# Input and output norms inside two attention loops, and a residual moved ahead in a third

**Profile.** The page is one execution under the profiler, slowest core; times in us unless marked ns, Lnnn a source line. Parts: engine busy times, 40 slices in busy tenths (PEclk is TensorE's granted clock), DMA queues, the critical chain, the costliest instruction groups (busy, mean ns, idle before and its releaser), DMA issues. The chain is left out here.

```text
span 2813.0 us, 43960 instructions
## 1 busy us (share of the span) xinstructions
PE 2425.7 (86%) x13859; PEld 1566.0 (56%) x13859; DVE 1681.3 (60%) x4441; ACT 1081.0 (38%) x2149; POOL 1081.6 (38%) x1464
## 2 busy tenths in 40 slices
PE   6997899999999878875989976999999999568865
PEld 3775566666666546554447755665555555245323
DVE  6886333333333467775258865477888878732665
ACT  3553222222222145551235542565555655310211
POOL 2333588830000056652433331455555645300331
PEclk9998899999999979995999996999999999655875
DMA  7000000000000030001200000000000000022001
GB/s 190 1 1 1 1 1 1 0 2 0 0 0 0 0 96 2 2 2 28 76 18 2 1 1 1 1 1 1 1 1 1 1 1 1 0 60 60 0 0 30
DMA packets 52015, 41.10 MB, mean 15 GB/s; under 512 B 11744, under 2 KB 42218, under 8 KB 51850
## 3 DMA queue, kind: packets, MB, share of 16 engines
q1 hardware_dynamic: 49698, 37.85, 4.9%
q10 hardware_dynamic: 2112, 1.13, 0.2%
q0 software_dynamic: 48, 0.13, 0.0%
HBM read 36.74 MB, written 2.36 MB: 14 GB/s over the span
## 5 line engine op out<-in xcount | busy, mean ns | idle before, releaser
L1309 DVE TENSOR_TENSOR big_b<-big_b,psum 128x512 f32<-128x512 f32 x256 | 176.0, 687 | 428.0 <-PE psum L1264 379.4
L1284 ACT ACTIVATE big_b<-psum 128x512 f32<-128x512 f32 x256 | 152.9, 597 | 513.9 <-PE psum L1262 513.9
L1253 PEld LDWEIGHTS psum<-big_a,big_b 128*128 128x128 f32 x2048 | 268.6, 192 | 121.5 <-issue 121.5
L1262 PE MATMUL psum<-xnT,big_a 128*128 (+1 forms) x512 | 263.8, 597 | 9.0 <-PEq L1115 9.0
L1253 PE MATMUL psum<-big_a,big_b 128*128 128x128 f32 x2048 | 269.5, 275 | 0.0
L1264 PE MATMUL psum<-xnT,big_a 128*128 (+1 forms) x512 | 262.3, 594 | 0.0
L1981 POOL TENSOR_TENSOR big_a<-big_a 128x512 f32<-128x512 f32 x100 | 128.5, 1285 | 308.0 <-DVE big_a L1961 237.5
L1711 PEld LDWEIGHTS psum<-big_b,big_a 128*128 128x128 f32 x1600 | 208.5, 196 | 66.7 <-issue 63.0
L803 POOL TENSOR_TENSOR big_b<-big_b 128x960 f32<-128x960 f32 x64 | 114.6, 1791 | 284.3 <-DVE big_b L738 284.3
L1711 PE MATMUL psum<-big_b,big_a 128*128 128x128 f32 x1600 | 218.8, 281 | 0.0
L469 POOL TENSOR_TENSOR all_rstd<-all_spread,minus_half 128x4 f32 x40 | 39.9, 1037 | 459.9 <-DVE all_spread L433 459.9
(11 more groups left out here) (359 smaller groups left out, 5057.1 us busy)
## 6 DMA issues: line engine op xcount, KB each, us to landing
big_b<-expert_weights SPq DMA_DIRECT2D x64, 128.0 KB, 3.0
big_a<-kernel_pad SPq DMA_DIRECT2D x8, 1024.0 KB, 9.8
x<-in_x_dram SPq DMA_DIRECT2D x4, 512.0 KB, 9.2
big_a<-in_L_ffn_w_gate_dram SPq DMA_DIRECT2D x1, 2048.0 KB, 8.5
big_a<-in_L_ffn_w_up_dram SPq DMA_DIRECT2D x1, 2048.0 KB, 13.5
out_dram<-x SPq DMA_DIRECT2D x8, 256.0 KB, 2.3
big_a<-in_L_ffn_down_w_dram SPq DMA_DIRECT2D x1, 1536.0 KB, 8.2
big_b<-in_ctx_dram SPq DMA_DIRECT2D x2, 720.0 KB, 12.3
```

The lines of the kernel that those rows point to most:

```text
L1253: ins = pe.matmul(sum_bank[order.index(e) % SUMS][:, j * P:(j + 1) * P], hidden[c % HIDDEN][r, j * P:(j + 1) * P], parts[c][2][r, :], star ...
L1262: pe.matmul(gate_bank[c % 2][:, :], gate, tokens, start=True, stop=True).then_inc(g_made.sem, 1)
L1284: act.activation(acted[c % 2], gate_bank[c % 2][:, :], ACT.Silu).then_inc(silu_ok.sem, 1)
L1309: dve.tensor_tensor(hidden[c % HIDDEN], acted[c % 2], up_bank[c % 2][:, :], ALU.mult).then_inc(h_ok.sem, 1)
```

**Starting point.**

- median of 3 runs: 2817.13 us (2816.19 to 2817.95)
- the profiled execution's own time: 2814.68 us
- its span: 2813.0 us
- busy: TensorE, VectorE, ScalarE, GpSimd: 2425.7 (86%), 1681.3 (60%), 1081.0 (38%), 1081.6 (38%) us
- one power on GpSimd, 128x4, in the first attention: 1.02 us
- probabilities of one tile scaled on GpSimd, 128x960: 1.79 us
- bias of one tile on GpSimd, 128x128: 0.46 us
- four statistics of a group on VectorE: 0.86 us
- four transposes of a group on TensorE, in the first attention: 0.66 us

**Task.**

```python
x = x + tanh(g_xattn[l]) * xattn_l(layernorm(x), ctx)
x = x + tanh(g_ffn[l]) * ffn_l(layernorm(x))

# layers 0 and 2: 8 heads of 64
q, k, v = heads(x @ Wq), heads(ctx @ Wk), heads(ctx @ Wv)
out = merge(softmax(q @ k.T * 64 ** -0.5) @ v) @ Wo + bo
# layer 1: 16 heads of 8, with biases on q, k, v and scores clipped to +-10000
# ffn of layers 0, 1, 2: mixture of 8 experts; it first needs router logits = layernorm(x) @ router
#   (layer 0: two routers, 16 columns; layer 2: a second layernorm with gamma and beta before the router)
```

**Change tried.** In `attention64` the input norm's joins of halves move from VectorE to GpSimd (`scale_and_shift`), and its normalisation from VectorE to ScalarE, as x times rstd plus a shift. The output norm, its transposes and the router product go into the same loop, which runs four iterations longer to drain; the stages `norm_stage` behind both calls are dropped, and in layer 0 `routing` now comes before `later_weights`. In `attention16` the residual of tile m-3 goes ahead of the first half of the clipping.

```diff
+        def scale_and_shift(pool, chain, g, double, done):
+            r = slice(g * G, g * G + G)
+            stats, moments, mean, rstd = all_stats[:, r, :], all_moments[:, :, r], all_mean[:, r], all_rstd[:, r]
+            a, c = (1 + EPS, EPS * EPS) if double else (1.0, EPS)
+            pool.tensor_tensor(moments[:, 0, :], stats[:, :, 1], stats[:, :, 4], ALU.add)
+            pool.tensor_tensor(moments[:, 2, :], stats[:, :, 2], stats[:, :, 5], ALU.add)
+            chain.then(pool.tensor_tensor(moments[:, 1, :], stats[:, :, 1], stats[:, :, 4], ALU.subtract))
+            pool.tensor_scalar(mean, moments[:, 0, :], 0.5, None, ALU.mult)
+            chain.then(pool.tensor_tensor(moments[:, 3, :], moments[:, 1, :], moments[:, 1, :], ALU.mult))
+            chain.then(pool.tensor_scalar(moments[:, 3, :], moments[:, 3, :], P / 4, None, ALU.mult))
+            chain.then(pool.tensor_tensor(moments[:, 2, :], moments[:, 2, :], moments[:, 3, :], ALU.add))
+            chain.then(pool.tensor_scalar(moments[:, 2, :], moments[:, 2, :], a / P, c, ALU.mult, ALU.add))
+            chain.then(pool.tensor_tensor(rstd, moments[:, 2, :], minus_half[:], ALU.pow))
+            chain.then(pool.tensor_tensor(moments[:, 0, :], mean, rstd, ALU.mult))
+            pool.tensor_scalar(all_shift[:, r], moments[:, 0, :], -1.0, None, ALU.mult).then_inc(done.sem, 1)
...
-            LAST = B + 1
+            LAST = B + 6
+            def tail_group(m, k):
+                g, rest = divmod(m - 4 - k, G)
+                return [g] if rest == 0 and 0 <= g < NG else []
...
# TensorE
+                        elif kind == "n":
+                            pe.wait_ge(*xn_out_ok(g + 1))
+                            for j in range(G):
+                                ins = pe.transpose(unit_bank[r % 2][:, j * P:(j + 1) * P], xn_out[:, j, :], ident[:])
...
                     def project(m):
                         after(pe, oT_ok, m + 1)
                         after(pe, x_ok, m)
+                        after(pe, lg_ok, (m - 5) // 4)
...
+                    def router_product(g):
+                        if n == 0 and g == 0:
+                            pe.wait_ge(*later(loads[later]))
+                        pe.wait_ge(*out_ok(g + 1))
+                        after(pe, lg_ok, g)
+                        after(pe, x_ok, min(g * G + 2 * G, B))
+                        for j in range(G):
+                            ins = pe.matmul(lg_bank[:, j * width:(j + 1) * width], xnT[:, g * GT + j * P:g * GT + (j + 1) * P], route[:],
+                                            start=True, stop=True)
+                        ins.then_inc(lg_made.sem, 1)
...
+                        for h in tail_group(m, 5):
+                            router_product(h)
                         if 0 <= behind < B:
                             project(behind)
                         for h in head_group(m, 3):
                             unit("t", h, 0)
+                        for h in tail_group(m, 4):
+                            unit("n", h, 0)
# ScalarE (normalise_out is the same on xn_out, tokens_out copies with gamma and beta where given)
+                    def normalise_in(g):
+                        act.wait_ge(*rstd_ok(g + 1))
+                        after(act, turned, g)
+                        for j in range(G):
+                            b = g * G + j
+                            ins = act.activation(xn[:, j, :], x[:, b, :], ACT.Identity, scale=all_rstd[:, b:b + 1], bias=all_shift[:, b:b + 1])
+                        ins.then_inc(xn_ok.sem, 1)
...
-                    tokens_in(0)
-                    tokens_in(1)
+                    for g in range(2):
+                        normalise_in(g)
+                        tokens_in(g)
...
+                        for h in head_group(m, 2):
+                            normalise_in(h)
+                        for h in tail_group(m, 4):
+                            tokens_out(h)
+                        for h in tail_group(m, 3):
+                            normalise_out(h)
# VectorE
-                        for h in head_group(m, 1):
-                            token_spread(h)
-                        for h in head_group(m, 2):
-                            normalise_in(h)
+                        for h in tail_group(m, 5):
+                            keep_logits(h)
+                        for h in tail_group(m, 1):
+                            out_moments(h)
# GpSimd
-                        for g in head_group(m, 2):
+                        for g in head_group(m, 1):
                             power(g)
+                        for g in tail_group(m, 2):
+                            out_power(g)
+                    out_power(NG - 1)
# attention16, VectorE
                     for m in range(-1, B + 2):
                         ahead, behind, older = m + 1, m - 1, m - 3
-                        if ahead < B:
-                            clip(ahead, 0)
                         if 0 <= older:
                             residual(older)
                         if ahead < B:
+                            clip(ahead, 0)
                             clip(ahead, 1)
# the stages
-        attention64(0, prefetch=later_loads)
+        attention64(0, prefetch=later_loads, route=router[0], width=2 * E)
+        routing("product")
         later_weights()
-        norm_stage(route=router[0], width=2 * E)
-        routing("product")
...
-        attention64(2)
-        norm_stage(double=True, gamma=gamma2, beta=beta2, route=router[2])
+        attention64(2, route=router[2], double=True, gamma=gamma2, beta=beta2)
         routing("top2")
```

More of the change, by code:

```diff
@@ L517, in norm_stage @@
                     s.close(NG)
+        all_shift = sb("all_shift", [P, B])
+        pool_steps = sig("pool_steps")
+        def scale_and_shift(pool, chain, g, double, done):
[13 more added lines that the diff above has]
+            pool.tensor_scalar(all_shift[:, r], moments[:, 0, :], -1.0, None, ALU.mult).then_inc(done.sem, 1)
         def attention64(n, prefetch=None, route=None, width=E, double=False, gamma=None, beta=None):
@@ L542, in attention64 @@
             sums = [cut(8).rearrange("p (i h) -> p i h", i=2) for _ in range(2)]
+            xn_out = cut(GT).rearrange("p (j d) -> p j d", j=G)
             q_made, k_made, q_ok, k_ok = sig("q_made"), sig("k_made"), sig("q_ready"), sig("k_ready")
@@ L549, in attention64 @@
             moments_ok = sig("moments_ready")
+            out_moments_ok = sig("out_moments_ready")
             biased, x_ok, chain_s = sig("x_biased"), sig("x_updated"), sig("attention_steps")
+            xn_out_ok, out_turned, out_ok, lg_made, lg_ok = (sig(k) for k in (
+                "xn_out_ready", "xn_out_turned", "xnT_out_ready", "logits_made", "logits_ready"))
+            out_rstd_ok = sig("out_rstd_ready")
             s_bank, t_bank, o_bank, wo_bank, unit_bank = psum[:, 0:2, :], banks[2:4], banks[4], banks[5], banks[6:8]
+            lg_bank = wo_bank[:, P:P + G * width]
             heads_of = s_bank[:, :, 0:4 * KEYS].rearrange("p i (h k) -> p i h k", h=4)
-            LAST = B + 1
+            LAST = B + 6
             def head_group(m, c):
@@ L570, in attention64 @@
                 units += [("t", h, 0) for h in head_group(m, 3)]
+                units += [("n", h, 0) for h in tail_group(m, 4)]
             place = {unit: r for r, unit in enumerate(units)}
-            copied = {"q": q_ok, "k": k_ok, "v": v_ok, "t": xnT_ok}
+            copied = {"q": q_ok, "k": k_ok, "v": v_ok, "t": xnT_ok, "n": out_ok}
             each = {"q": 4, "k": 4, "v": 4, "t": 1, "n": 1}
-            made = {"q": q_made, "k": k_made, "v": v_made, "t": turned}
+            made = {"q": q_made, "k": k_made, "v": v_made, "t": turned, "n": out_turned}
             def bank_of(unit):
@@ L697, in tokens_in, with normalise_out, tokens_out @@
                         act.copy(xnT[:, g * GT:(g + 1) * GT], bank_of(("t", g, 0))[:, :]).then_inc(xnT_ok.sem, 1)
-                    tokens_in(0)
-                    tokens_in(1)
+                    def normalise_out(g):
+                        act.wait_ge(*out_rstd_ok(g + 1))
+                        after(act, out_turned, g)
+                        for j in range(G):
+                            b = g * G + j
+                            ins = act.activation(xn_out[:, j, :], x[:, b, :], ACT.Identity, scale=all_rstd[:, b:b + 1], bias=all_shift[:, b:b + 1])
+                        ins.then_inc(xn_out_ok.sem, 1)
+                    def tokens_out(g):
+                        act.wait_ge(*out_turned(g + 1))
+                        dst, src = xnT[:, g * GT:(g + 1) * GT], bank_of(("n", g, 0))[:, :]
+                        if gamma is None:
+                            act.copy(dst, src).then_inc(out_ok.sem, 1)
+                        else:
+                            act.activation(dst, src, ACT.Identity, scale=gamma[:, 0:1], bias=beta[:, 0:1]).then_inc(out_ok.sem, 1)
```

(38 more changed lines are left out.)

**Forecast.** TensorE was taken to pace the 64-wide attentions' loops, with the gain behind them. From 2817 us, 32 for the two 64-wide attentions and 15 for the 16-head one came off, giving 2770 us, range 2752 to 2794.

**After the run.** The edit saved 1.5% of the run time.

The changed kernel takes 2774.55 us (median of 4 runs, 2774.16 to 2776.41) against 2816.66 us before (4 runs): a ratio of 0.9852, 95% interval [0.9835, 0.9869], 42.1 us less. The profiled execution took 2774.71 us, with a span of 2773.0 us. Busy time fell on VectorE from 1681.3 to 1596.5 us and on TensorE from 2425.7 to 2411.3 us, and rose on ScalarE from 1081.0 to 1133.9 us and on GpSimd from 1081.6 to 1134.6 us.

The account below looks back on a forecast made before the run.

Parts of the forecast that it names:

- TensorE bounds the loop: 64-wide attentions: TensorE is busy 188.20 of 192.00 us, so taking VectorE work out gains at most 3.8 us.
- at each start: Start of each 64-wide attention: both first groups pass GpSimd one after the other before any query, losing 2 us.
- each 64-wide attention ends 16 us earlier: Sum per 64-wide attention: -37.5 + 10.2 + 9 + 2, about -16 us, so -32 for two.
- The tail: Last group's output norm to logits, left behind each 64-wide attention's loop: 10.2 us.
- the last group's statistics follow the last residual: First step of the tail behind the 64-wide loop: output norm statistics, put at 0.9 us.
- the four ScalarE tiles: In the tail behind the 64-wide loop: four tiles on ScalarE, about 1.1 us.
- the last router product: In the tail behind the 64-wide loop: router products, put at 1.5 us.
- the hand-overs: In the tail behind the 64-wide loop: hand-overs, put at about 1.5 us.
- The stage that goes away: Behind the 64-wide loop, last residual to logits: nothing but the output norm runs, 37.5 us.
- The loop was to lose 9 us: 64-wide loop: TensorE pays 1.75 us a group for transposes and router products, exposed in about five of eight.
- 15 us come from the 16-head attention: 16-head attention: nearly all the values product's 20.8 us wait for the residual goes; VectorE limits next, so 15 us.
- GpSimd might hold up the probabilities: 64-wide attentions: if GpSimd's small operations take twice 0.29 us, TensorE waits 98 us, time near 2868; slower: chance 0.04.

**Why the prediction was right, and which terms were off.**

**The main cause.** The change takes 42.1 us off (2816.66 to 2774.55). Most of it is the output norm of the two 64-wide attentions, which was a stage of 36.8 us between last residual and logits and now overlaps the attention's own loop: 12.05 us of it stay behind the loop, which itself grew by 5.7. With the output norm alone put back in a stage of its own, the kernel took 2807.13 us, 32.6 more. (In that run VectorE's scaling of later weights, 1.5 us that both kernels have on the path, also stood ahead of the norm again.) The other part is the residual in the 16-head attention, which now comes ahead of both halves of the clipping: with its old order alone put back, the kernel took 2787.46 us, 12.9 more. The two traces give 11.7 us for the 16-head attention, 249.45 to 237.75, and the run with the order put back had 249.32.

**That TensorE bounds the loop, so VectorE's relief is worth at most 3.8 us there: right.** With the input norm alone back on VectorE the kernel took 2772.62 us against 2774.55, no difference that its runs can tell. The input norm's move costs 2.2 us at each start, because two chains of 3.6 us on GpSimd now stand ahead of the first queries (forecast: 2), and gives 2.6 us back inside the loop (214.89 to 212.31 us with the output norm apart): 1.6 in the first group (8.66 to 7.04 us between two tiles' scores) and 0.18 in each of the five behind it. Taken together it is nothing.

**That each 64-wide attention ends 16 us earlier: right in the sum.** Measured by the same marks, from the first statistics to the last logits, 16.9 us in layer 0 and 15.3 in layer 2. The forecast was 16.3 for each. That the sum came out so well is in part luck: three terms were off, and they cancel.

- The tail was put at 10.2 us and took 12.05. The step that failed was to let the last group's statistics follow the last residual: VectorE's program has the logits copy of the group before ahead of them, and that copy waits for TensorE's router product, 2.0 us. With the two swapped and nothing else the tail was 10.07 us and the kernel took 2768.72 us, 5.8 less than the changed kernel. Within the tail the four ScalarE tiles took 1.65 us where 1.1 was assumed, and the last router product took 1.89 us, at a granted clock of 0.57, where 1.5 was assumed; the hand-overs took less than the 1.5 given them. The Trainium skill, ScalarE: Activation LUTs, section What ACT_TABLE_LOAD costs, states that each per-partition pointer for scale or bias adds about 93 ns to an activation; from its figures an activation of 128 elements with two such pointers is estimated at 479 ns. The trace agrees: 478 to 516 ns for each of these.
- The stage that goes away was put at 37.5 us, on the reading that nothing but the output norm runs between the last residual and the logits. In layer 0, 1.5 us of it (258.18 to 259.64) is VectorE scaling later layers' weights, work that moved and did not go away, and 0.7 is the logits copy itself. In layer 2, which the sum took as equal, it is 35.8 us from start to start, against 37.1 in layer 0.
- The loop was to lose 9 us and lost 5.7. A group's transposes and router products were priced at 1.75 us by instructions of the same kind; from start to start they lengthen the loop by 0.44 and 0.89, so 1.33, in six groups (forecast: five) 8.0 us, since overlapping starts cost less than the durations add up to. The input norm's move gave 2.6 of them back, which the forecast hadn't counted.

**That 15 us come from the 16-head attention: the mis-sized term.** The wait of TensorE for the residual, 20.8 us in 200, is gone from the list, and comes back at 20.9 with the order put back. But only 11.7 us came of it, because the next limit behind that wait was not, as forecast, VectorE alone. Before the first scores of every fourth tile TensorE waits for GpSimd, which multiplies the next group's keys with a mask behind the subtractions and the bias of the tile before: in all seven such stops the scores start 0.09 to 0.11 us after that product ends. On this path the residual counts for 0.11 us only, and that is what the tile gained (9.28 to 9.17 us), while TensorE's stop grew from 2.6 to 3.0 us. In the tile behind the stop TensorE runs in part at 1.2 GHz; it took 7.4 to 9.2 us where it had mostly taken 7.85, longest where the granted clock was lowest, 9.24 us at 0.65. Only the other two of four gained their full 0.85. A wait that disappears is worth its time only in tiles where nothing else holds the engine. VectorE is the next limit only at the stage's end, where it runs without a gap, 5.97 us a tile; over 200 us it still waits 32.5 for scores. That the mask sets these stops is read from the traces; no run moved it.

**What was left out.** In layer 0 the scaling of later weights moved behind the routing, 1.5 us on the path, which the forecast sum of 2770 us did not have. The measured time is 4.6 us above it, and the 3.3 missing in the 16-head attention and these 1.5 make 4.8.

**That GpSimd might hold up the probabilities of the 64-wide attentions and bring the time near 2868 us: it didn't happen.** Its small steps cost 0.3 us as they did before, a whole chain 3.6 us, and GpSimd was idle for 0.85 us again before the next tile's probabilities came.

**What to carry to other kernels.**

Ask first which engine paces a loop, and judge a move of work by that engine alone: taking 24 us of work from an engine that isn't the pace (VectorE, 159 to 135 of 192 us) gave nothing in all, while folding a latency-bound stage into the loop gave 33 us although it made the loop itself longer. When a stage is folded in, its last group still runs alone, so look at the program order of each engine in the last iterations: a copy that waits for another engine, put ahead of the first step of that chain, cost 2 us each time. A wait removed from the list of waits is an upper bound, to be cut by the iterations in which another wait takes its place. Where the profile names no releaser for a stop, look in the program for what the instruction waits for, and in the timeline for which of these ends just ahead of it.

**What the runs showed that was not expected.**

VectorE's first join of halves, an addition of 128x4, took 0.17 us when GpSimd was idle (at 24.05 us, before the change) and 1.16 us when it started 0.6 us after GpSimd's 1.79 us product had begun (at 136.12 us with the input norm back on VectorE, the product at 135.48), ending 0.01 us after it; four normalisations took 1.11 us with GpSimd idle (at 29.58 us in the same run) and 2.11 or 2.80 beside that product (at 144.05 and 60.38). On ScalarE four took 1.65 us in the drain, and all 64 of the output norm 478 to 516 ns each. The Trainium skill, SBUF — State Buffer, section Who interferes with whom, states that a VectorE instruction with two SBUF inputs contends with a GpSimd instruction that reads SBUF, and the later one is blocked; by that rule the trace agrees for the join. It didn't show in the time, as TensorE set the pace.

TensorE's stops in the 16-head attention, for which the list of waits names no releaser, come 6 times in 200 us before the change, after it and with the residual's order put back, and in each the scores start about 0.1 us after GpSimd's last mask product. After such a stop TensorE works at the lower clock for a while: in the 3.4 us behind the stop at 1109.73 to 1112.75 us the granted clock was 0.53, and the scores took 1.98 us against 1.09. GpSimd's mask ahead of its subtractions might shorten each stop; it wasn't tried.
